# Four-layer mixture-of-experts block on one core: the third layer's mixing done group by group, with ACT weighing the returned rows and the batch row added in PSUM

**Profiler page.** How to read it: one execution, slowest core, us unless ns; L and a number is a source line. 1 busy time by engine, 2 the same in 40 slices (tenths; PEclk the granted TensorE clock), 3 DMA queues, 4 the chain that set the end, 5 groups by cost and what they waited for, 6 DMA issues and landing times.

```text
span 764.9 us, 11720 instructions
## 1 busy us (share of the span) xinstructions
PE 577.6 (76%) x3597; PEld 399.5 (52%) x3603; DVE 429.1 (56%) x1189; ACT 275.7 (36%) x604; POOL 226.1 (30%) x229
## 2 busy tenths in 40 slices
PE   6826999944988679888599340079998378999997
PEld 4723777742555432233359340069998254555554
DVE  4217899955787661668703388015554666564443
ACT  6634444434565313333013010046665152322111
POOL 8001444430000040122534342738886200000000
PEclk9959999985799755999799856589999587899999
DMA  8859000042000000000520200130000100000000
GB/s 229 213 169 318 6 1 0 0 153 68 1 1 1 0 0 1 1 2 11 153 71 29 82 1 0 56 85 17 18 21 21 57 0 1 1 14 1 15 14 15
DMA packets 45762, 35.31 MB, mean 46 GB/s; under 512 B 4295, under 2 KB 39467, under 8 KB 45723
## 3 DMA queue, kind: packets, MB, share of 16 engines
q1 hardware_dynamic: 43451, 30.09, 14.1%
q0 software_dynamic: 2272, 4.72, 1.9%
HBM read 22.83 MB, written 11.97 MB: 46 GB/s over the span
## 4 chain that ended last, share of the span: by engine, by line
PE 62%; DVE 14%; ACT 6%; POOL 5%; issue 5%; DMA 4%; SPq 3%; ACTq 0%; POOLq 0%; DVEq 0%
PE bank L634 58%; DVE st L1595 2%; PE bank L754 2%; DVE xr L1612 2%; POOL rows L538 2%; POOL rows L562 2%; ACT R L1286 1%; SPq L395 1%; DMA vwd<-R 1%; DVE work L1689 1%; PE bank L732 1%; ACT work L1410 1%; DVE mv L1602 1%; DVE R L1854 1%; DMA work<-outs 1%
## 5 line engine op out<-in xcount | busy, mean ns | idle before, releaser
L634 PE MATMUL bank<-m2T,work 128*128 128x128 f32 x752 | 104.2, 285 | 6.2 <-ACT accb L1457 4.6
L634 PEld LDWEIGHTS bank<-m2T,work 128*128 128x128 f32 x752 | 94.1, 197 | 14.7 <-issue 8.1
L634 PEld LDWEIGHTS bank<-R,work 128*128 128x128 f32 (+1 forms) x736 | 82.1, 184 | 18.6 <-issue 14.1
L634 PE MATMUL bank<-R,work 128*128 128x128 f32 (+2 forms) x736 | 88.8, 281 | 2.6 <-DVE X L1699 2.1
L634 PE MATMUL bank<-work,R 103*32 103x512 f32 (+1 forms) x320 | 87.9, 635 | 0.9 <-issue 0.9
L487 POOL TENSOR_TENSOR rstd<-ve,nhalf 128x4 f32<-128x4 f32 x28 | 28.9, 1061 | 179.4 <-DVE ve L1605 179.3
L1590 DVE TENSOR_SCALAR m2T<-R 128x512 f32 (+1 forms) x54 | 33.4, 618 | 80.1 <-PE bank L634 78.7
L634 PE MATMUL bank<-work,m1T 128*128 (+2 forms) x432 | 63.6, 291 | 1.4 <-ACT work L1477 1.4
L1505 ACT ACTIVATE work<-bank,b1T 128x128 f32<-128x128 f32 x184 | 52.4, 368 | 30.5 <-PE bank L634 30.5
L634 PE MATMUL bank<-R,grpque 32*128 32x308 f32 (+3 forms) x224 | 56.6, 560 | 7.3 <-ACT grpque L1352 4.0
L499 POOL TENSOR_TENSOR work<-work,rs 128x1232 f32<-128x1232 f32 x15 | 33.7, 2248 | 86.3 <-DVE rs L1709 86.3
(11 more groups left out here) (320 smaller groups left out, 955.0 us busy)
## 6 DMA issues: line engine op xcount, KB each, us to landing
R<-in_L_ffn_W SPq DMA_DIRECT2D x2, 2048.0 KB, 8.9
vwd<-R SPq DMA_DIRECT2D x4, 616.0 KB
R<-rows SPq DMA_DIRECT2D x9, 264.0 KB, 4.1
R<-vwd SPq DMA_DIRECT2D x4, 576.0 KB, 5.6
work<-outs SPq DMA_DIRECT2D x8, 256.0 KB, 3.7
R<-in_L_ffn_w SPq DMA_DIRECT2D x3, 512.0 KB, 7.4
rows<-R SPq DMA_DIRECT2D x1, 1518.0 KB, 12.9
rows<-R SPq DMA_DIRECT2D x1, 1056.0 KB, 7.0
```

Of the source, the lines that this page charges most:

```text
L634: return pe.matmul(o, l, r, start=start, stop=stop)
```

**Old kernel.**

- device time, median of three runs (lowest to highest): 762.86 us (762.84 to 764.36)
- the profiled execution: device time, span: 766.69 us, 764.9 us
- its busy shares: PE 76%, PEld 52%, DVE 56%, ACT 36%, POOL 30%
- its mean granted TensorE clock: 0.856 of full
- chain that ended last, by engine: PE 62%, DVE 14%, ACT 6%, POOL 5%, issue 5%, DMA 4%, SPq 3%

**Task.**

```python
x = x + _L1_ffn_ref(_layernorm(x), L1_ffn_Wr, L1_ffn_W1, L1_ffn_W2)
x = x + _L2_xattn_ref(_layernorm(x), ctx_1024, L2_xattn_W, L2_xattn_b)
x = x + _L2_ffn_ref(_layernorm(x), L2_ffn_W1, L2_ffn_b1, L2_ffn_W2, L2_ffn_b2)

def _L1_ffn_ref(x, Wr, W1, W2):      # top-1 of 8 experts, capacity t / 8
    ...
    ye = ye * (pe * valid.astype(ye.dtype))[:, :, None]
    y = jnp.zeros((t, d), dtype=x.dtype).at[dispatch.reshape(-1)].add(ye.reshape(E * cap, d))

def _L2_xattn_ref(x1, x2, W, b):
    W1 = W[:, :d1]
    W2 = W[:, d1:]
    part1 = jnp.einsum('bld,ed->ble', x1, W1)
    part2 = jnp.einsum('bld,ed->be', x2, W2) / x2.shape[1]
    return part1 + part2[:, None, :] + b
```

**Modification.**

- ACT multiplies the returned rows by the gate weight in place (`f1_weighed`), group by group; DVE adds a group with one operation of 128x512 instead of four of 128x128.
- DVE's order goes by group: sum, statistics and moments of a group, with the norm of an earlier group between them; likewise for the addition of the products and the norm for `f2`.
- `rowc` is no longer added by POOL. A product of a row of ones (one partition) with the batch row opens each PSUM bank, and the four products of the group accumulate onto it.
- TensorE's order and ACT's copies follow the groups. A constant `onesr` of one partition is written at the start.

```diff
--- before.py
+++ after.py
@@ -32,7 +32,7 @@
 TOP = ALPHA * LIMIT / (1.0 + math.exp(-ALPHA * LIMIT))
 MASKED = -1e30
 NZERO = 3
-NCONST = 28
+NCONST = 29
 DW = D + 4
 NBLK = (T * P + E * (P - 1)) // P
 NU = G + E * G
@@ -71,7 +71,7 @@
 SIGNALS |= {"av": [("a1", G), ("a3", G)]}
 SIGNALS |= {"p": [(s, T - 1) for s in HEADED], "last": [(s, 1) for s in HEADED]}
 SIGNALS |= {"mx": [(s, 3 * T) for s in HEADED], "exp": [("a0", T), ("a3", G)],
-            "pte": [("a0", 4 * T), ("a3", G)], "xb": [("a0", G), ("a1", G), ("a2", G)],
+            "pte": [("a0", 4 * T), ("a3", G)], "xb": [("a0", G), ("a1", G)],
             "x": [("a0", T), ("f0", G), ("a1", G), ("a2", G), ("a3", G)],
             "q": [("a1", G), ("a3", G)], "qe": [("a1", G), ("a3", G)],
             "lg": [("f0", 1), ("f1", G), ("f3", 2)], "lge": [("f0", 1), ("f1", G), ("f3", 2)],
@@ -276,6 +276,7 @@
         nhalf = sb("nhalf", [P, T])
         pad = sb("pad", [P, 1])
         ones1 = sb("ones1", [P, 1])
+        onesr = sb("onesr", [1, P])
         st = sb("st", [P, T, 6])
         mv = sb("mv", [P, T, 2])
         ve = sb("ve", [P, T])
@@ -456,6 +457,7 @@
             c(pool.iota(blank[:, :, D:D + 1].bitcast(I32), pattern=[[P, NBLK], [0, 1]], base=T * P, channel_multiplier=1))
             c(pool.memset(nhalf[:, :], -0.5))
             c(pool.memset(ones1[:, :], 1.0))
+            c(pool.memset(onesr[:, :], 1.0))
             c(pool.memset(blk[:, :], 1.0))
             c(pool.affine_select(out=blk[:, :], in_=blk[:, :], compare_op=ALU.is_ge, fill=0.0,
                                  base=0, pattern=[[-DH1, H]], channel_multiplier=1))
@@ -587,10 +589,6 @@
                 returned("f1", 2 * u, srt1, res1, outs1)
                 returned("f1", 2 * u + 1, srt1, res1, outs1)
             pow_rstd("a2")
-            for g in range(G):
-                pool.wait_ge(*at("a2_ln", g + 1))
-                pool.tensor_tensor(X4(g), X4(g), rowc[:, g, :].unsqueeze(1).to_broadcast([P, J, D]),
-                                   ALU.add).then_inc(sem("a2_xb"), 1)
             pow_rstd("f2")
             dispatch("f2", rows2)
 
@@ -1115,12 +1113,30 @@
 
 
             pe.wait_ge(*at("f1_y", E))
-            turn("a2")
-            for g in range(G):
+            def a2_tokens(g):
+
+                mm(b4(g)[:, :, :], onesr[:, :], rowc[0:1, g, :].unsqueeze(1).to_broadcast([1, J, P]), True, False)
+                pe.wait_ge(*at("a2_ln", g + 1))
+                if g >= 2:
+                    pe.wait_ge(*at("a2_xte", g - 1))
+                for j in range(J):
+                    i = pe.transpose(b4(6 + g % 2)[:, j, :], xn[:, J * g + j, :], ident[:, :])
+                i.then_inc(sem("a2_xt"), 1)
+
+            def a2_products(g):
                 pe.wait_ge(*at("a2_xte", g + 1))
                 for j in range(J):
-                    i = mm(b4(g)[:, j, :], xnT[:, g, j * P:(j + 1) * P], w3T[:, 0, :])
+                    i = mm(b4(g)[:, j, :], xnT[:, g, j * P:(j + 1) * P], w3T[:, 0, :], False, j == J - 1)
                 i.then_inc(sem("a2_out"), 1)
+
+            a2_tokens(0)
+            a2_tokens(1)
+            a2_products(0)
+            a2_tokens(2)
+            a2_products(1)
+            a2_tokens(3)
+            a2_products(2)
+            a2_products(3)
 
 
             pe.wait_ge(*at("a2_x", G))
@@ -1493,7 +1509,26 @@
             with act.Fori(1, E // 2) as i:
                 relu1(i, 0)
                 relu1(i, 1)
-            turned("a2")
+
+            def f1_weighed(g):
+                act.wait_ge(*at(f"f1_got{g}", 16))
+                for t in range(J * g, J * (g + 1)):
+                    i = act.activation(back[:, t, :], back[:, t, :], ACT.Copy, scale=gs[:, 9, t:t + 1])
+                i.then_inc(sem("f1_bk"), 1)
+
+            def a2_tokens(g):
+                act.wait_ge(*at("a2_xt", g + 1))
+                act.activation(xnT[:, g, :], bank[6 + g % 2][:, :], ACT.Copy).then_inc(sem("a2_xte"), 1)
+
+            act.wait_ge(*at("f1_wt", 1))
+            f1_weighed(0)
+            f1_weighed(1)
+            f1_weighed(2)
+            a2_tokens(0)
+            f1_weighed(3)
+            a2_tokens(1)
+            a2_tokens(2)
+            a2_tokens(3)
             rows_turned("f2", NBLK)
 
             def relu2(k, a):
@@ -1985,7 +2020,8 @@
             dve.wait_ge(*at("f1_gexp", 1))
             c(dve.tensor_reduce(gs[:, 1, :], lg[:, :, :], AXX, ALU.add))
             c(dve.reciprocal(gs[:, 2, :], gs[:, 1, :]))
-            c(dve.scalar_tensor_tensor(gs[:, 9, :], gs[:, 3, :], float(CAP), gs[:, 2, :], ALU.is_lt, ALU.mult))
+            dve.scalar_tensor_tensor(gs[:, 9, :], gs[:, 3, :], float(CAP), gs[:, 2, :], ALU.is_lt, ALU.mult
+                                     ).then_inc(sem("f1_wt"), 1)
 
             dve.wait_ge(*at("ld_w1_l1", 16))
             dve.wait_ge(*at("ld_w2_l1", 16))
@@ -2013,18 +2049,37 @@
             result1(E // 2 - 1, 0)
             result1(E // 2 - 1, 1)
 
-            for g in range(G):
-                summed("f1", g, lambda t: gs[:, 9, t:t + 1])
+            def a2_start(g):
+                dve.wait_ge(*at("f1_bk", g + 1))
+                dve.tensor_tensor(grp(X[:, :, :], g), grp(back, g), grp(X[:, :, :], g), ALU.add
+                                  ).then_inc(sem("f1_add"), 1)
+                dve.wait_ge(*at("f1_add", g + 1))
                 stats("a2", g)
-            norm("a2")
-            for g in range(G):
+                moments("a2", g)
+
+            def a2_add(g):
                 dve.wait_ge(*at("a2_out", g + 1))
-                dve.wait_ge(*at("a2_xb", g + 1))
                 dve.tensor_tensor(grp(X[:, :, :], g), b4(g), grp(X[:, :, :], g), ALU.add).then_inc(sem("a2_x"), 1)
                 dve.wait_ge(*at("a2_x", g + 1))
                 stats("f2", g)
-
-            norm("f2")
+                moments("f2", g)
+
+            a2_start(0)
+            a2_start(1)
+            normal("a2", 0)
+            a2_start(2)
+            normal("a2", 1)
+            a2_start(3)
+            normal("a2", 2)
+            a2_add(0)
+            normal("a2", 3)
+            a2_add(1)
+            normal("f2", 0)
+            a2_add(2)
+            normal("f2", 1)
+            a2_add(3)
+            normal("f2", 2)
+            normal("f2", 3)
             dve.wait_ge(*at("f2_ln", G))
             c = Steps(dve, sem("f2_c"))
             c(dve.tensor_tensor(gs[:, 0, :], xn[:, :, 0], xn[:, :, 1], ALU.add))
```

**Effect.** Faster: a run takes 0.65% less time than it did.

| | before | after |
|---|---|---|
| device time, median (lowest to highest) | 762.91 us (754.29 to 765.64) | 757.64 us (750.42 to 762.32) |
| ratio, 95% interval | | 0.9935 [0.9908, 0.9961] |
| profiled execution: span, mean granted clock | 764.9 us, 0.856 | 759.6 us, 0.855 |
| stretch: returned rows there to end of second norm | 32.10 us | 29.82 us |

The kernel became faster by 0.65%. The ratio leaves out executions that lie over 1.5% above the fastest of their kernel, so it is not the quotient of the medians. The profiled executions differ by 5.3 us, but only 2.3 us of it lie in the stretch that the change touches. The profiled execution of before took 766.69 us, longer than any of the 20 in the table, so what it shows outside the stretch has to be read with care.

What follows compares the result with a forecast made beforehand. DVE was taken to bound the 32.1 us stretch; the new order was to need 26.7 us, a gain of 5.4 us, less 0.5 us of waits for TensorE: 4.9 us, so 758.0 us, range 756.3 to 760.2.

Steps and rivals of the forecast that it cites:

- DVE bounds the stretch: Returned rows' arrival to end of second norm: DVE sets the 32.1 us, idling about 3 us for the first product.
- A step of sum, statistics, moments and norm every 3.14 us, 26.7 us in all: Stretch: eight steps at the fourth layer's pace, 25.1 us, plus 1.3 us first weighing and 0.3 us last reciprocal root.
- The norm without POOL beside it, 4.2 us instead of 7.3: First norm of the stretch: 7.26 us while POOL added the batch row; both norms expected at 4.2 us.
- Weighing on ACT, 1.3 us in front against 1.8 us saved: Start of the stretch: four sums fall from 1.14 to 0.68 us each; ACT's first weighing adds 1.3 us.
- DVE's waits for TensorE, taken as 0.5 us: Products of groups 1 and 2 could keep DVE waiting up to 2.5 us; 0.5 us taken as likely.
- the clock of before as 0.50 and then 0.83: TensorE in the stretch before the change: clock 0.50 until it had worked for a while, then 0.83.
- its 4.5 us a group with DVE's 6.3 us: Stretch at half clock: TensorE estimated at 4.5 us a group against DVE's 6.3, but bunched late.
- What the stretch loses the kernel loses: Expert numbers, dispatch and experts wait for the second norm unchanged, so the kernel should lose what the stretch loses.
- The reversal that the forecast named as strongest: Experts behind, 80 us of TensorE, run 6% longer at lower clock, giving all back: 763 us; slower 0.02, same 0.05.

**Why the prediction was nearly right, and which term was too small.**

**Outcome and main cause.** The kernel went from 762.91 to 757.64 us, ratio 0.9935 [0.9908, 0.9961]; forecast were 758.0 us and a gain of 4.9 us. What the change shortens is the third layer's mixing, the stretch from the arrival of the returned rows to the end of the second norm: 32.1 us in both traces of before, 29.8 and 28.2 us in two traces of the change. A norm goes over 16 tiles, in four groups; a turn is TensorE's transposition of a group's normed tiles, and a one-row product is the batch row, multiplied into a PSUM bank by a row of ones. Two things together shorten the stretch. POOL no longer adds the batch row beside DVE's first norm: with that part alone (the four one-row products issued before all turns) the norm fell from 7.26 to 4.20 us and the stretch to 28.6 us. And the order by group puts DVE's sums and norms beside TensorE's turns and products: with DVE's old order put back and all else changed, DVE waited 9.2 us for TensorE and the stretch took 35.0 us, more than before.

The batch row is the larger part. Moved alone, ahead of the turns, it shortened the stretch by 3.5 us, and the whole change gave 2.3 and 3.9 us: the change puts the one-row products between the turns and pays for it with waits. With the one-row products ahead, the order by group would be worth far less than the 5.1 us between 35.0 and 29.8 us, by an estimate: the batch row moved alone gave 28.6 us, ACT's weighing takes another 0.4 us off, and the change with its one-row products ahead took 26.75 us, which leaves about 1.5 us for the order. DVE's old order with ACT's weighing and the one-row products ahead was not run.

**DVE bounds the stretch: right before, not quite after.** Before, DVE was busy 28.6 of 32.1 us. After, TensorE held it back twice in one trace, by 1.39 and 1.52 us, and once in the other, by 1.39 us.

**A step of sum, statistics, moments and norm every 3.14 us, 26.7 us in all: right.** With the one-row products issued ahead of the turns the chain ran without a wait and took 26.75 us. The term was read from the fourth layer, which had this order already.

**The norm without POOL beside it, 4.2 us instead of 7.3: right**, shown by moving the batch row alone (4.20 us).

**Weighing on ACT, 1.3 us in front against 1.8 us saved: right.** Alone it shortened the stretch by 0.4 us.

**DVE's waits for TensorE, taken as 0.5 us: the step that failed.** The forecast named the right place, the products of the second and third group at half clock, with up to 2.5 us of waiting, and then counted 0.5 us without a sum that gives it; with 2.5 us its gain would have been 2.9 us. The waits were 2.91 us in one trace, where TensorE worked from 442.0 to 457.9 us at 1.2 GHz, and 1.39 us in the other, where the clock rose about 5 us earlier in the stretch. The forecast also gave the clock of before as 0.50 and then 0.83. The 0.83 is the mean of a window (455.0 to 458.6 us) with about 1.2 us at 0.50 and 2.4 us at full clock: the clock of before rose at about 456.2 us, after the first group's products. Each one-row product has the 512 columns of its bank and took 2.07 us at half clock for one row of work, so a group cost TensorE 4.75 us against DVE's 3.14. The forecast had compared its 4.5 us a group with DVE's 6.3 us for two steps, but where the norms and turns of the last groups meet the additions of the first, one group per step is wanted.

**What the stretch loses the kernel loses: it fits the averages, not the first pair of traces.** In the first pair the experts' stage, unchanged, took 2.4 us longer (the clock rose about 10.8 us behind its first turn instead of 3.4, and TensorE waited 0.85 us longer for its rows) and the last stage 5.4 us less. The reversal that the forecast named as strongest, a lower clock in the experts' stage, thus came in part, but as chance: in a second pair of traces the experts' stage took 91.7 us before and 90.6 us after, the last stage 169.7 us before and 170.7 us after. Without the stretch all traces of these kernels lie between 725.3 and 732.8 us; the two of before (732.8 and 731.4 us) lie above the two of the change (729.8 and 730.8 us), but by less than that spread. A gain of 2.3 to 3.9 us in the stretch fits the 4.0 us (2.4 to 5.6) between the means of all executions, 761.9 and 757.9 us; that the difference of the first medians, 5.3 us, is larger needs no further cause, though a small effect of the change on the later clock can't be excluded by these times. So the forecast time was nearly exact by luck as well: the stretch gained 1 to 2.6 us less than the 4.9 us forecast, and a later measurement of both kernels had means only 2.3 us apart.

**Left open.** The one-row products ahead of the turns shortened the stretch by another 1.5 us against the trace of the change in which the clock also rose early, and by 3.1 us against the one at half clock; the kernel's time, ratio 0.9967 [0.9926, 1.0007] to before, did not resolve it.

**What to carry to other kernels.**

When a chain goes one by one over several engines, add up each engine's time per group at the clock that it may really have, and compare it with the pace of the leading engine at the place where the stages overlap, not on average. Work that waits for nothing, such as a bias row into an empty PSUM bank, belongs ahead of the wait, not between the steps that others wait for. Measure each part of a change alone: here one part alone gave about as much as the whole. Where executions of one kernel spread by more than the change is worth, judge the change by its own stretch in the trace, and take a second trace of both kernels before explaining any difference elsewhere.

**What the runs showed of the hardware that was not expected.**

- A TensorE busy 15.85 of 15.9 us stayed at 1.2 GHz all that time; in another execution of the same program the clock rose about 10.8 us behind the first turn of the stretch. In the unchanged experts' stage the clock rose 3.4 us behind the first turn in one trace and about 10.8 us in another.
- Three POOL additions of 128x512 (1.3 us each) cost DVE's norm of 16 tiles 3.1 us; the fourth came behind the norm. POOL's reciprocal roots on 128x4 (about 1 us each) beside the same norm cost nothing that shows: 4.20 us with them alone.
- A product of one row by 512 columns took 2.07 us at half clock, more than the four 128x128 products of a group (1.91 us), which have 512 columns together and 128 rows each: here the time went with the columns, not with the rows.
